# Values' projection of a three-sublayer decoder as four 128x128 products per job, copied out in four pieces of 64 partitions

## The chip, the core and the metric

The kernel runs on one core of one Trainium2 chip. TensorE (PE in the profile, its weight loads PEld), VectorE (DVE), ScalarE (ACT), GpSimd (POOL) and SyncE (SP, which issues transfers) each take their own list of instructions in order and meet at semaphores. The metric is the device time of one execution in microseconds (us).

## What is computed

A batch of 64 sequences of 64 tokens with 128 channels passes three sublayers, in float32: causal self-attention with 16 heads of 8 channels, cross-attention to a context of 96 channels followed by a two-layer network, and a rotary attention block with a mixture of experts (8 experts, the best 2 per token). Each attention needs the values, one product per token with a weight matrix:

```
v = jnp.einsum('bte,fe->btf', query, in_proj_weight)   # self: its third part, 128 -> 128
v = (y @ Wv + bv).reshape(B, M, NUM_HEADS, HEAD_DIM)   # cross: 96 -> 128
v = (x @ wv).reshape(B, S, HEADS, HEAD_DIM)            # rotary: 128 -> 128
out = jnp.einsum('bhqk,bhkd->bhqd', attn, v)
```

Query and key go the same way; the rest (layer norms, softmax, expert choice) stays as it is.

## The kernel before

The 4096 tokens are 8 tiles of 512 (SUB = 4 pieces of 128 tokens, that is 8 sequences). A tile times a sublayer is a **job**, so there are 24 jobs, in three kinds: SELF, CROSS and ROTARY. Each job has 4 **pairs** of sequences. `walk` lays out the order: for every pair, on TensorE, some steps of neighbouring jobs (`steps_at(n, p, 0)`), the attention product of the pair before (`attend`, L1223), the masks and scores of the next pair (`scores`, L1182 and L1195), the transposes of this pair's shifted scores (`transpose_scores`, L1207), and more steps (`steps_at(n, p, 1)`). VectorE takes the row maximum of the scores and subtracts it (`shift_scores`, L1395 and L1399), and divides the attention product by its last column (`normalise`, L1409 and L1411). ScalarE takes the exponential of the transposed scores out of PSUM (`exps`, L1254). There is one set of score banks, so the scores of a pair wait for the subtraction of the pair before.

The table `STEPS` says at which pair a step of a neighbouring job stands. The step `v`, the values of the next job, stands at pair 0 for SELF and CROSS jobs and at pair 1 for ROTARY ones. It is one step on TensorE (`values`, L1075) and one on ScalarE (`values_out`, L1300). Its product goes into one of the four PSUM banks of a ring, which most steps take in turn; a bank is free again when its reader has counted `ring_drained`.

Values are kept in `vbd`, two buffers by job parity. A column block of 18 holds two heads, each 8 channels and a one; head 2k is on partitions 0 to 63 (the keys of a sequence) and head 2k+1 on partitions 64 to 127, zeros elsewhere. So for each sequence b and each half q of the heads the product must land on the partitions of half q. Before the change `values` does this with TensorE itself: 16 products of 64 tokens by 64 weight columns, whose output goes to partitions 64q to 64q+63. `values_out` then copies each half of the partitions in one instruction of 512 elements, dense in PSUM and in runs of 8 in `vbd`.

After the last pair come the experts (`experts_pe` and the like, lines 816 to 928), about 175 us that the step `v` does not enter.

Of the kernel before, what the change touches and what calls it, by code (L numbers as in the profile page):

```python
# [26 lines left out]
ACT = mybir.ActivationFunctionType  # L27
AX = mybir.AxisListType

P = 128  # L30
BATCH, SEQ, E, CE = 64, 64, 128, 96
HEADS, D = 16, 8
TOKENS = BATCH * SEQ
TILE, SUB = 512, 4
# [129 lines left out]
for t, slots in MOVE_SLOTS.items():  # L164
    for name, slot in zip(MOVES, slots):
        n = JOB_OF[t, ROTARY] + 2
# [190 lines left out]
def _build(nc, ctx, a, out):  # L357
    def sb(name, shape, dt=F32):
        return ctx.enter_context(nc.sbuf_tensor(name, shape, dt))
# [50 lines left out]
    vbd = [sb(f"vbd{r}", [P, 2 * SUB * VW]) for r in range(2)]  # L410
# [65 lines left out]
    ring = [ctx.enter_context(nc.psum_tensor(f"ring{r}", [P, 512], F32)) for r in range(BANKS)]  # L476
# [576 lines left out]
    def _(pe):  # L1053
        mm = nc.tensor.matmul
# [13 lines left out]

        def values(ps_g, src, w):

            halves = w.rearrange("p (k q d) -> p q k d", q=2, d=D)
            for b in range(2 * SUB):
                for q in range(2):
                    o = ps_g[SEQ * q:SEQ * q + SEQ, b * SEQ:(b + 1) * SEQ].rearrange("p (k d) -> p k d", d=D)
                    last = mm(o, src[:, b * SEQ:(b + 1) * SEQ], halves[:, q], start=True, stop=True)  # L1075
            return last

        def drained(u):
# [7 lines left out]
        def use(name, n):  # L1086
# [54 lines left out]
            elif name in ("h0", "h1"):  # L1141
                k = int(name[1])
                last = mm(ps_g[:], w1[:, k * P:(k + 1) * P], oT[:], start=True, stop=True)  # L1143
            elif name == "ff":
                for s in range(SUB):
                    for k in range(2):
                        last = mm(ps_g[:, s * P:(s + 1) * P], h1T[:, k, s * P:(s + 1) * P], w2[:, k, :],  # L1147
                                  start=(k == 0), stop=(k == 1))
            elif name == "lg":
                for s in range(SUB):  # L1150
                    last = mm(ps_g[:, s * EXPERTS:(s + 1) * EXPERTS], hT[:, s * P:(s + 1) * P], w_r[:],
                              start=True, stop=True)
            elif name == "rk":
                rank = ps_g[:, 0:SUB * EXPERTS].rearrange("p (s e) -> p s e", s=SUB)
                mm(rank, const[:, C_LOW:C_LOW + P], sel[:], start=True, stop=False)
                last = mm(rank, ones[:], carried[:, 0:SUB, :], start=False, stop=True)
                if t in (TILES_A - 1, TILES - 1):
                    last = mm(ps_g[:, SUB * EXPERTS:(SUB + 1) * EXPERTS], ones[:], carried[:, SUB, :],
                              start=True, stop=True)
            elif name == "v":  # L1160
                src, w = {SELF: (xT, w_a[:, 2, :]), CROSS: (cT, w_x[0:CE, 2, :]), ROTARY: (xT, w_f[:, 2, :])}[kind]
                last = values(ps_g, src, w)
            else:
                w = {(SELF, "q"): w_a[:, 0, :], (SELF, "k"): w_a[:, 1, :], (CROSS, "q"): w_xqk[:, 0, :],
                     (CROSS, "k"): w_xqk[0:CE, 1, :], (ROTARY, "q"): w_f[:, 0, :], (ROTARY, "k"): w_f[:, 1, :],
                     (ROTARY, "qr"): w_f[:, 3, :], (ROTARY, "kr"): w_f[:, 4, :]}[kind, name]
                last = mm(ps_g[:], w, (cT if kind == CROSS and name == "k" else xT)[:], start=True, stop=True)  # L1167
# [78 lines left out]
    def _(act):  # L1246
# [46 lines left out]

        def values_out(u, n):
            act.wait_ge(ring_filled, u.filled())
            v = vbd[n % 2][:].rearrange("p (k c) -> p k c", c=2 * (D + 1))
            ps = ring[u.bank][:].rearrange("p (k c) -> p k c", c=D)
            for q in range(2):
                rows = slice(SEQ * q, SEQ * q + SEQ)
                last = nc.scalar.activation(v[rows, :, q * (D + 1):q * (D + 1) + D], ps[rows], ACT.Copy)  # L1300
            last.then_inc(ring_drained[u.bank], 1)

        def use(name, n):
# [32 lines left out]
            if name == "v":  # L1336
                values_out(u, n)
                return
# [325 lines left out]
```

## Time and profile before

| what | before |
|---|---|
| median of 3 runs | 647.15 us (640.95 to 647.58) |
| the profiled execution, own time | 645.74 us |
| its span in the profile | 643.8 us |
| PE busy | 574.3 us, 89% of the span |
| DVE busy | 469.2 us, 73% |
| ACT busy | 380.3 us, 59% |
| chain that ended last | PE 63%, DVE 18%, issue 7%, POOL 6%, DMA 3%, ACT 3% |

Busy time is a sum over stages that have different limits. The chain that ended last goes back from the last instruction, at each step to what released it; it says where a shorter instruction could shorten the span. Matmul ends in a profile are modelled, so the starts of neighbouring groups are the safer measure of what a step takes. A float32 product is recorded as two MATMUL rows, a float32 transpose as one.

### The profile page before, as it was taken

Reading aid. Unit: us, or ns where it says so; the run is one execution under the profiler, and the core shown is the slowest. Engines: PE = TensorE matmul, PEld = TensorE weight load, DVE = VectorE, ACT = ScalarE, POOL = GpSimd, SP = SyncE. Lnnn points to the kernel's source line nnn. Section 1 sums busy time; section 2 is a strip of 40 time slices with the busy share of each in tenths; the row PEclk is TensorE's granted clock in tenths of the full one; section 3 lists DMA queues with packets and bytes.
Section 4 is the critical chain, followed back from the end, with each engine's and each line's share of the span. In section 5 each row is a group of like instructions: output and inputs, shape, how many; then the busy total and the mean of one; then the engine's idle time right before and its main releaser. Section 6 shows DMA issues by size and latency. Waiting matters only on the chain.

```text
span 643.8 us, 29847 instructions
## 1 busy us (share of the span) xinstructions
PE 574.3 (89%) x12373; PEld 456.1 (71%) x12373; DVE 469.2 (73%) x1136; ACT 380.3 (59%) x759; POOL 262.4 (41%) x370
## 2 busy tenths in 40 slices
PE   3888899989999989799999989987699998999990
PEld 1556677767766766566766766665599998999990
DVE  4667788787878788779898989969865573343562
ACT  3545566656665666466667565543476666766750
POOL 6101111111122133246346475654347777754451
PEclk9799999999999999799999999987999999999995
DMA  4232413020100101001010100110123122332445
GB/s 130 68 106 66 129 36 106 28 85 4 48 4 19 40 13 32 26 16 53 13 45 32 36 20 28 36 35 11 43 75 89 56 88 76 110 99 66 134 143 175
DMA packets 45268, 38.98 MB, mean 61 GB/s; under 512 B 11553, under 2 KB 37729, under 8 KB 45137
## 3 DMA queue, kind: packets, MB, share of 16 engines
q1 hardware_dynamic: 36736, 24.22, 13.1%
q0 software_dynamic: 4320, 8.92, 4.2%
q10 hardware_dynamic: 4080, 3.93, 2.0%
q8 instruction: 101, 1.65, 1.1%
q14 instruction: 31, 0.25, 0.1%
HBM read 18.75 MB, written 12.01 MB: 48 GB/s over the span
## 4 chain that ended last, share of the span: by engine, by line
PE 63%; DVE 18%; issue 7%; POOL 6%; DMA 3%; ACT 3%; SPq 1%; POOLq 0%; DVEq 0%; ACTq 0%
PE ps_s L826 14%; PE ring L1207 9%; PE ring L834 7%; PE ring L1167 7%; PE ps_s L1195 6%; PE ring L1223 6%; DVE rmax L1395 5%; DVE shifted L1399 5%; PE ring L1066 3%; PE ps_s L1182 2%; PE ring L1075 2%; PE ring L1147 2%; DVE stats L1419 1%; PE ring L1143 1%; PE ring L816 1%
## 5 line engine op out<-in xcount | busy, mean ns | idle before, releaser
L1254 ACT ACTIVATE probsT<-ring 128x512 f32<-128x512 f32 x192 | 104.6, 594 | 132.9 <-PE ring L1207 132.3
L1395 DVE TENSOR_REDUCE rmax<-ps_s 128x16 f32<-128x1024 f32 x96 | 117.1, 1220 | 23.3 <-PE ps_s L1195 22.0
L1399 DVE TENSOR_TENSOR shifted<-ps_s,rmax 128x1024 f32<-128x1024 f32 x96 | 117.6, 1225 | 10.2 <-DVE rmax L1395 0.5
L1207 PEld LDWEIGHTS ring<-const,shifted 128*128 128x128 f32 x768 | 85.1, 144 | 42.9 <-issue 42.3
L1207 PE MATMUL ring<-const,shifted 128*128 128x128 f32 x768 | 108.8, 286 | 4.4 <-DVE room L1485 3.2
L1223 PEld LDWEIGHTS ring<-vbd,probsT 128*32 128x32 f32 x6144 | 63.9, 111 | 45.4 <-issue 28.3
L923 DVE TENSOR_TENSOR room<-room,ps_s 128x384 f32<-128x384 f32 x71 | 39.3, 554 | 76.0 <-PE ring L834 59.8
L790 POOL DMA_INDIRECT y_dram<-room x71 | 70.3, 990 | 53.0 <-DVE room L928 40.8
L1223 PE MATMUL ring<-vbd,probsT 128*32 128x18 f32 x6144 | 73.5, 187 | 10.4 <-issue 6.9
L826 PE MATMUL ps_s<-room 128*128 128x128 f32 x648 | 81.5, 276 | 1.3 <-issue 0.8
L826 PEld LDWEIGHTS ps_s<-room 128*128 128x128 f32 x648 | 76.7, 192 | 2.0 <-issue 1.5
L1601 POOL DMA_INDIRECT moved_dram<-moved,pos_i x56 | 55.7, 994 | 53.3 <-PE ps_s L1195 34.1
L1195 PE MATMUL ps_s<-room,qT 32*64 32x256 f32 x1536 | 67.6, 396 | 10.0 <-issue 5.6
L1536 POOL TENSOR_TENSOR pt<-mv,small 128x4 f32<-128x4 f32 x24 | 4.8, 201 | 173.3 <-DVE mv L1424 173.3
L834 PE MATMUL ring<-w_exp,room 128*128 x426 | 59.1, 275 | 0.5 <-DVE room L928 0.5
L867 ACT ACTIVATE room<-w_exp 128x768 f32 x54 | 45.3, 843 | 18.8 <-issue 18.3
L834 PEld LDWEIGHTS ring<-w_exp,room 128*128 128x128 f32 x426 | 53.2, 192 | 0.7 <-issue 0.7
L1300 ACT ACTIVATE vbd<-ring 64x512 f32<-64x512 f32 x48 | 30.4, 633 | 20.8 <-PE ring L1075 20.5
L1409 DVE RECIPROCAL rden<-ring 128x16 f32<-128x16 f32 x96 | 23.8, 248 | 22.8 <-PE ring L1223 22.1
L888 ACT ACTIVATE room<-ps_s 128x384 f32<-128x384 f32 x71 | 33.7, 474 | 2.8 <-PE ps_s L826 2.8
L1536 POOL TENSOR_TENSOR rstd<-pt,small 128x4 f32<-128x4 f32 x32 | 33.2, 1036 | 2.5
L1195 PEld LDWEIGHTS ps_s<-room,qT 32*64 32x64 f32 x1536 | 24.0, 134 | 13.5 <-issue 7.2
(189 smaller groups left out, 926.8 us busy)
## 6 DMA issues: line engine op xcount, KB each, us to landing
room<-kS SPq DMA_DIRECT2D x96, 64.0 KB
room<-moved_dram SPq DMA_DIRECT2D x71, 65.0 KB, 1.9
room<-y_dram ACTq DMA_DIRECT2D x10, 256.0 KB, 3.2
room<-in_x SPq DMA_DIRECT2D x8, 256.0 KB, 3.5
cin<-in_ctx SPq DMA_DIRECT2D x8, 192.0 KB, 2.9
w_exp<-in_L_ffn_wg SPq DMA_DIRECT2D x8, 192.0 KB, 3.1
w_exp<-in_L_ffn_wu SPq DMA_DIRECT2D x8, 192.0 KB, 2.9
w_exp<-in_L_ffn_wd SPq DMA_DIRECT2D x8, 192.0 KB, 3.2
```

Source lines behind the costliest of these rows:

```text
L790: G.indirect_dma_start(out=y_dram, in_=yb[r], in_offset=None, out_offset=bass.IndirectOffsetOnAxis(ap=xb[r].bitcast(I32)[:, E:E + 1], axis ...
L826: last = mm(bank[r][:, k * P:(k + 1) * P], w, xbT[r], start=True, stop=True)
L834: last = mm(y_bank[r], hh[r][:, k * P:(k + 1) * P], weights(e, W_DOWN + k * E, E), start=(k == 0), stop=(k == HC - 1))
L867: nc.scalar.activation(w_held[c % HELD], w, ACT.Copy).then_inc(w_copied, 1)
L1167: last = mm(ps_g[:], w, (cT if kind == CROSS and name == "k" else xT)[:], start=True, stop=True)
L1195: last = mm(ps_s[SEQ * b:SEQ * b + SEQ, g], qT[r][some, tok:tok + SEQ], kbd[r][some, :, tok:tok + SEQ], start=not causal, stop=True)
L1207: last = nc.tensor.transpose(ring[u.bank][:, k * P:(k + 1) * P], flat[:, c:c + P], ident)
L1223: last = mm(ring[u.bank][rows, c:c + 2 * (D + 1)], probsT[p % 2][:, k, rows], vbd[r][:, at:at + 2 * (D + 1)], start=True, stop=True)
L1254: nc.scalar.activation(probsT[p % 2][:, 4 * g:4 * g + 4, :], ring[u.bank][:].rearrange("p (k c) -> p k c", c=P), ACT.Exp, scale=SCALE)\
L1395: V.reduce_max(rmax[p % 2][:].rearrange("p (g k) -> p g k", g=GROUPS), ps_s, AX.X).then_inc(rmax_ready, 1)
L1399: V.tensor_tensor(shifted[p % 2][:].rearrange("p (g k) s -> p g k s", g=GROUPS), ps_s, rmax[p % 2][:].rearrange("p (g k) -> p g k", g=GROU ...
L1601: G.indirect_dma_start(out=moved_dram, in_=moved[b][:, k, s, :], in_offset=None, out_offset=bass.IndirectOffsetOnAxis(ap=pos_i[b][:, k, s: ...
```

## The change

TensorE multiplies each piece of 128 tokens (two sequences) by the whole 128 weight columns, with four products in place of 16. The output then has sequence b of the two on partitions 64b to 64b+63, and all heads in the columns. ScalarE sorts it: for each of b and q one instruction reads 64 partitions (4 pieces x 8 heads x 8 channels, 256 elements) and writes them to partitions 64q to 64q+63 of `vbd`. Two of the four pieces therefore write other partitions than they read.

```diff
         def values(ps_g, src, w):
 
-            halves = w.rearrange("p (k q d) -> p q k d", q=2, d=D)
-            for b in range(2 * SUB):
-                for q in range(2):
-                    o = ps_g[SEQ * q:SEQ * q + SEQ, b * SEQ:(b + 1) * SEQ].rearrange("p (k d) -> p k d", d=D)
-                    last = mm(o, src[:, b * SEQ:(b + 1) * SEQ], halves[:, q], start=True, stop=True)
+            for s in range(SUB):
+                last = mm(ps_g[:, s * P:(s + 1) * P], src[:, s * P:(s + 1) * P], w, start=True, stop=True)
             return last
...
         def values_out(u, n):
             act.wait_ge(ring_filled, u.filled())
-            v = vbd[n % 2][:].rearrange("p (k c) -> p k c", c=2 * (D + 1))
-            ps = ring[u.bank][:].rearrange("p (k c) -> p k c", c=D)
-            for q in range(2):
-                rows = slice(SEQ * q, SEQ * q + SEQ)
-                last = nc.scalar.activation(v[rows, :, q * (D + 1):q * (D + 1) + D], ps[rows], ACT.Copy)
+            v = vbd[n % 2][:].rearrange("p (s b k c) -> p b s k c", s=SUB, b=2, c=2 * (D + 1))
+            ps = ring[u.bank][:].rearrange("p (s k q d) -> p q s k d", s=SUB, q=2, d=D)
+            for b in range(2):
+                for q in range(2):
+                    last = nc.scalar.activation(v[SEQ * q:SEQ * q + SEQ, b, :, :, q * (D + 1):q * (D + 1) + D],
+                                                ps[SEQ * b:SEQ * b + SEQ, q], ACT.Copy)
             last.then_inc(ring_drained[u.bank], 1)
```

No step changes its place, and semaphores are counted as before; lines after the change stand two or three lower in number. On TensorE, at the first SELF job whose `v` stands ahead of another job's `oT` (transposes of the attention output `att`), the list before reads

```order
L1195 MATMUL ps_s<-room,qT 64x256 x8
L1207 MATMUL ring<-const,shifted 128x128 x8
L1075 MATMUL ring<-w_a,xT 64x64 x16
L1066 MATMUL ring<-const,att 128x128 x4
L1223 MATMUL ring<-vbd,probsT 32x18 x32
```

and in the changed kernel

```order
L1192 MATMUL ps_s<-room,qT 64x256 x8
L1204 MATMUL ring<-const,shifted 128x128 x8
L1072 MATMUL ring<-w_a,xT 128x128 x4
L1066 MATMUL ring<-const,att 128x128 x4
L1220 MATMUL ring<-vbd,probsT 32x18 x32
```

The 16 products became 4, between the same neighbours. On ScalarE, at the same place, before

```order
L1254 ACTIVATE probsT<-ring 128x512 x2
L1300 ACTIVATE vbd<-ring 64x64x8 x2
L1350 ACTIVATE oT<-ring 128x512
L1254 ACTIVATE probsT<-ring 128x512 x2
L1273 ACTIVATE xh<-room,shift,rstd 128x128 x4
```

and in the changed kernel

```order
L1251 ACTIVATE probsT<-ring 128x512 x2
L1297 ACTIVATE vbd<-ring 64x4x8x8 x4
L1348 ACTIVATE oT<-ring 128x512
L1251 ACTIVATE probsT<-ring 128x512 x2
L1270 ACTIVATE xh<-room,shift,rstd 128x128 x4
```

Two copies of 512 elements became four of 256, again with nothing else moved.

## Rows read from the trace of the kernel before

**Rows 1.** The page: busy time by engine, and the chain that ended last.
```profile
PE 574.3 (89%) x12373; PEld 456.1 (71%) x12373; DVE 469.2 (73%) x1136; ACT 380.3 (59%) x759; POOL 262.4 (41%) x370
...
PE 63%; DVE 18%; issue 7%; POOL 6%; DMA 3%; ACT 3%; SPq 1%; POOLq 0%; DVEq 0%; ACTq 0%
```

**Rows 2.** Groups by form: busy us, mean ns of one, idle before it.
```profile
L1300 ACT ACTIVATE vbd<-ring 64x512 f32<-64x512 f32 x48 | 30.4, 633 | 20.8 <-PE ring L1075 20.5
...
L1075 PE MATMUL ring<-w_a,xT 128*64 128x64 f32 x256 | 10.3, 237 | 0.1
```

**Rows 3.** Chain in order of time (start, us, what): first and last values step.
```profile
30.69 1.08 PE ring L1075 x32
...
347.64 1.08 PE ring L1075 x32
```

**Rows 4.** Timeline of PE (start, us, instruction) around a SELF values step.
```profile
127.15 1.09 PE L1207 MATMUL ring<-const,shifted 128*128 128x128 f32 x8
128.17 1.15 PE L1075 MATMUL ring<-w_a,xT 128*64 128x64 f32 x32
129.26 0.66 PE L1066 MATMUL ring<-const,att 128*128 128x128 f32 x4
129.84 0.74 PE L1223 MATMUL ring<-vbd,probsT 128*32 128x18 f32 x64
```

**Rows 5.** Timeline of PE where four plain products stand in that place.
```profile
165.05 1.09 PE L1207 MATMUL ring<-const,shifted 128*128 128x128 f32 x8
165.98 1.06 PE L1140 MATMUL ring<-w_a,oT 128*128 128x128 f32 x8
166.87 0.60 PE L1066 MATMUL ring<-const,cin 128*96 128x128 f32 x4
167.40 0.74 PE L1223 MATMUL ring<-vbd,probsT 128*32 128x18 f32 x64
```

**Rows 6.** Timeline of ACT behind the step of rows 4.
```profile
129.37 1.28 ACT L1300 ACTIVATE vbd<-ring 64x512 f32<-64x512 f32 x2 [0.38 <-PE ring L1075]
130.68 0.60 ACT L1350 ACTIVATE oT<-ring 128x512 f32<-128x512 f32 x1
131.88 1.08 ACT L1254 ACTIVATE probsT<-ring 128x512 f32<-128x512 f32 x2 [0.61 <-PE ring L1207]
```

**Rows 7.** Timeline of ACT: copies of 128 elements in a row.
```profile
418.10 1.28 ACT L1291 ACTIVATE moved<-hres,rstd 128x128 f32<-128x128 f32 x4 [1.11 <-POOLq L1541]
```

**Rows 8.** Timeline of DVE behind a CROSS values step that starts at 80.50.
```profile
82.96 0.26 DVE L1409 RECIPROCAL rden<-ring 128x16 f32<-128x16 f32 x1 [0.33 <-PE ring L1223]
...
83.77 1.23 DVE L1395 TENSOR_REDUCE rmax<-ps_s 128x16 f32<-128x1024 f32 x1 [0.23 <-PE ps_s L1195]
```

**Rows 9.** Chain at the first ROTARY values step.
```profile
200.70 1.11 PE ring L1075 x32
...
201.83 0.60 ACT vbd L1300
...
202.44 0.66 ACT vbd L1300
...
203.13 0.88 ACT xh L1273 x3
```

**Rows 10.** Timeline of PE: scores behind that ROTARY step.
```profile
202.68 0.69 PE L1195 MATMUL ps_s<-room,qT 32*64 32x256 f32 x16 [0.23 <-DVE shifted L1399]
```

**Rows 11.** Chain: two early stretches in which PE waits for nothing shown.
```profile
37.64 2.51 issue
...
72.05 1.86 issue
```

**Rows 12.** Timeline of PE after a wait, and the windows view there (us, busy, PEclk).
```profile
260.68 1.94 PE L1207 MATMUL ring<-const,shifted 128*128 128x128 f32 x8 [3.20 <-DVE room L1485]
...
267.40 1.09 PE L1207 MATMUL ring<-const,shifted 128*128 128x128 f32 x8
...
262.00:266.00 4.00, 4.00 (x73) 2.50 (x71) 2.48 (x9) 1.94 (x4) 0.00 (x0) 0.50 0.01 4
```

## The prediction, made before the changed kernel ran

> **What bounds the kernel now.** I read the page first: PE is busy 89% of the span and holds 63% of the chain that ended last, VectorE 18%, ScalarE 3% [rows 1]. So a shorter TensorE step can pay and a longer ScalarE step need not cost, but only place by place. I therefore looked in the chain in order of time for the 24 values steps. Eleven of them lie on it with PE before and behind them, the first at 30.69 us and the last at 347.64 us [rows 3]; a twelfth, at 200.70 us, is on it with ScalarE's copies behind it [rows 9]. The other twelve are off it: at that moment the chain runs through VectorE's subtraction, a norm's factors on GpSimd, or an early wait for data. Then I read the timelines of PE, ScalarE and VectorE around the steps to see how much each could move.
>
> **TensorE.** By the groups the old form is 256 recorded products of 237 ns mean in a kind of job, two rows for each of 16 products, with pairs of products side by side in the two halves of the array [rows 2]. Since ends are modelled I count from start to start. In a SELF place, from the start of the score transposes (127.15) to the start of the attention product (129.84) there are 2.69 us: 1.02 to the values step, 1.09 for it, 0.58 for the four transposes behind it [rows 4]. The trace of before also has the new form in such a place: L1140 is four products of 128 tokens by 128 columns, recorded as eight rows, with the same transposes ahead and four transposes behind. There the same distances are 0.93, 0.89 and 0.53, together 2.35 us (165.05 to 167.40) [rows 5]. So the step is worth 2.69 - 2.35 = 0.34 us: 0.20 in the products, 0.09 ahead of them and 0.05 behind, where the form of the products no longer changes from one group to the next. For CROSS jobs, with 96 input rows, I take the same: the old step takes 1.08 us on the chain in a SELF job (at 30.69) and in a CROSS job (at 347.64) alike [rows 3]. Where the attention product follows directly (the step at 30.69), only the 0.20 counts.
>
> Does VectorE let the gain through? Behind a CROSS step it waited 0.33 us for the attention product and 0.23 us for the scores [rows 8], so its next maximum can start about 0.33 us earlier. Behind a ROTARY step the scores wait 0.23 us for VectorE's subtraction [rows 10]; there nothing is won. Eight of the eleven steps, from 80.57 us on, sit in stretches where PE leads until VectorE or a transfer takes over: 8 x 0.34 = 2.7 us. The three early ones (0.20 + 2 x 0.34 = 0.88 us) stand among stretches of 2.51 and 1.86 us in which PE waits for nothing that the profile shows [rows 11]. Such a stretch may end at a fixed time and swallow what was won ahead of it, or may not: between 0 and 0.88 I take the middle, 0.4.
>
> **ScalarE.** It gets 48 more instructions. A pair of 512-element copies takes 1.28 us, the second starting 0.61 after the first [rows 6, 9]. No row has 256 elements over 64 partitions, nor a write to other partitions than were read. Bounds by the nearest rows: four copies of 128 elements, back to back, take 1.28 us [rows 7], so below, four pieces cost no more than the pair does now (+0); above, each piece costs as much as a 512-element one, 4 x 0.633 = 2.53 us (+1.25) [rows 2]. Halving the elements should save part of the 0.61 but not its fixed part. From 128 elements at 1.28 / 4 = 0.32 to 512 at 0.61, 256 lies at 0.32 + (0.61 - 0.32) / 3 = 0.42, so I take 4 x 0.42 = 1.67 us, +0.39 per job, as an estimate nearer the low end, since both ends of the line are rows.
>
> The Trainium skill, "ScalarE: Activation LUTs", section "What ACT_TABLE_LOAD costs", speaks against cutting a copy in pieces: an ACTIVATE with immediate scale and bias has a fixed 186 ns beside 0.833 ns per element, and neighbours overlap by some 93 ns. By its figures, as an estimate, four of 256 would take 4 x 399 - 3 x 93 = 1317 ns and two of 512 would take 2 x 612 - 93 = 1131 ns, so +0.19 us. The trace shows the pair at 1.28, without that overlap. With +0.19 in place of +0.39 the sum below would end 0.2 us lower.
>
> What hides the +0.39? In SELF and CROSS places ScalarE does the values, then the copy of `oT`, and then stands idle for 0.61 us until the score transposes come [rows 6]. Against the products those transposes keep their distance but for 0.05 us, so up to about 0.55 us more per job costs nothing. What is late next, past that, is the exponential, for which the next attention product waits. The ring bank is no limit: the values leave it at 129.37 + 1.28 = 130.65, and it is taken over by the second half of the next score transposes, whose first half lets ScalarE go on at 131.88 [rows 6], about 1 us later. In ROTARY places there is no such gap: the copies run straight into the layer norm's application [rows 9], which TensorE and the exponentials wait for. There the copies start 0.29 earlier (0.09 + 0.20) and take 0.39 longer, so what follows is 0.1 us late. Only the step at 200.70 is on the chain with this: +0.1 us. At the other seven the chain is on VectorE or GpSimd.
>
> **Sum.** -2.7 - 0.4 + 0.1 = -3.0 us. The profiled execution took 645.74 us, which gives 642.7. It lies 1.4 us under the median of the runs shown, 647.15, from which the same step gives 644.1. I say 643.4, the middle of the two, which is 3.0 us under a start of 646.4; the rivals are counted from there too.
>
> **Rivals.**
> *The gain stays hidden.* VectorE is busy 73% [rows 1], and if it takes over just behind each step, or stalls elsewhere take up the slack, perhaps a quarter of 3.0 us is left: 646.4 - 0.8 = 645.6. The 0.33 us that VectorE waits [rows 8] speaks against it. Also here: the new products keep the old distances, so that nothing is saved, which the 0.89 of rows 5 contradicts.
> *ScalarE becomes the limit, slower than before.* If a piece costs its upper bound, the step is 1.25 us longer. Past 0.55 us it delays the exponentials of SELF places, where the next attention product comes right behind: 8 jobs x 0.70 = 5.6 us; CROSS places have a longer TensorE step there and absorb it. At the ROTARY places whose margin is small, 1.25 - 0.29 = 0.96 at the one on the chain and about 0.5 at three others, 2.5 us. The gain of TensorE at the CROSS steps remains: six of the eight late ones, 2.0. Together +6.1 us: 646.4 + 6.1 = 652.5. It decides from about +0.75 us per job, a piece of (1.28 + 0.75) / 4 = 0.51 us: there SELF places lose 8 x 0.20 and the ROTARY one 0.46, together the 2.0 that the CROSS ones win. That a half-width copy should cost as much as a full one is what speaks against it.
> *The granted clock.* After PE waited 3.20 us, at 260.68, the granted clock is 0.50, its 1.2 GHz level rather than 2.4, and eight transposes take 1.94 us instead of 1.09 [rows 4, 12]; at 267.40 eight are back at 1.09, so the stretch costs half of 6.7, 3.4 us. If moved work removes such a stretch: 643.4 - 3.4 = 640.0; if it makes a new one, 646.8. The wait there ends with VectorE's add, which the change doesn't move, so I expect it to stay.
>
> **Chances and range.** Forecast 0.55; hidden 0.18; ScalarE 0.09; clock 0.18, two thirds of it downwards. The runs shown spread from 640.95 to 647.58 with nothing changed, about 1%, so a difference under 1% can't be told from none. Likeliest case alone: 640.5 to 645.5. The range reaches down to 640.95 - 3.4 = 637.5, and up to 650.5, past the hidden gain and the new slow stretch and short of the full ScalarE case, which leaves out less than 2 in 10. Faster by over 1% (under 640.7) needs a gained clock stretch or a gain on all 24 steps: 0.16. Slower by over 1% (over 653.6) needs the ScalarE case at more than its bound here: 0.06. Within 1%: 0.78.
>
> **What would show it.** In the changed kernel's timeline: the values step 0.89 us from start to start, and 2.35 us from score transposes to attention product; four copies in about 1.67 us; a remaining gap of some 0.2 us ahead of the exponentials in SELF places; ScalarE busier by about 24 x 0.39 = 9 us, and TensorE's rows for the step down from 768 to 192. The forecast is wrong if a piece takes over 0.51 us, if the exponentials come late in SELF places, if the attention product starts no earlier behind the step, or if the slow stretches lie elsewhere.

## The result, and the profile after

| | before | after |
|---|---|---|
| median on the same chip | 646.50 us (6 runs, 640.95 to 648.78) | 635.87 us (6 runs, 633.80 to 636.94) |
| profiled execution, its span | 645.74, 643.8 us | 635.84, 634.0 us |
| ratio, 95% interval | | 0.9857 [0.9817, 0.9897] |

The changed kernel is 1.4% faster, below the range's lower end of 637.5 us. Ratios here leave out runs over 1.5% above a kernel's fastest, while the medians in the tables are of all runs.

The page of the changed kernel, against [rows 1]: busy time by engine, the queue that fetches instructions, and the chain that ended last.

```profile
PE 567.7 (90%) x11797; PEld 453.7 (72%) x11797; DVE 467.2 (74%) x1136; ACT 387.8 (61%) x807; POOL 261.9 (41%) x370
...
q8 instruction: 96, 1.57, 1.0%
...
PE 63%; DVE 21%; issue 5%; POOL 4%; DMA 3%; ACT 3%; SPq 1%; POOLq 0%; DVEq 0%; ACTq 0%
```

TensorE lost 576 rows (768 to 192 for the step), ScalarE is 7.5 us busier, and the chain's share of "issue" fell from 7% to 5%. The same queue in the page of before held

```profile
q8 instruction: 101, 1.65, 1.1%
```

The timeline of PE in the SELF place of [rows 4], changed kernel (start us, us, instruction):

```profile
120.42 1.10 PE L1204 MATMUL ring<-const,shifted 128*128 128x128 f32 x8
121.35 1.05 PE L1072 MATMUL ring<-w_a,xT 128*128 128x128 f32 x8
122.24 0.60 PE L1066 MATMUL ring<-const,att 128*128 128x128 f32 x4
122.77 0.74 PE L1220 MATMUL ring<-vbd,probsT 128*32 128x18 f32 x64
```

From start to start 0.93, 0.89 and 0.53, together 2.35 us, as [rows 5] foretold. ScalarE at the same place, against [rows 6], and its group by form against [rows 2]:

```profile
122.44 1.63 ACT L1297 ACTIVATE vbd<-ring 64x256 f32<-64x256 f32 x4 [0.18 <-PE ring L1072]
124.10 0.60 ACT L1348 ACTIVATE oT<-ring 128x512 f32<-128x512 f32 x1
125.09 1.08 ACT L1251 ACTIVATE probsT<-ring 128x512 f32<-128x512 f32 x2 [0.40 <-PE ring L1204]
...
L1297 ACT ACTIVATE vbd<-ring 64x256 f32<-64x256 f32 x96 | 38.2, 398 | 17.0 <-PE ring L1072 16.1
```

Four pieces take 1.63 us, and ScalarE still stands idle for 0.40 us before the exponential.

The term that the forecast lacks shows in the view of waits, where PE's idle time is put down to "issue", that is to nothing the profile shows (line, releaser, us in total, times, longest). Before:

```profile
PE ring L1223 <- issue: 6.9, 13, 1.9
...
PE ps_s L1195 <- issue: 5.6, 4, 2.5
...
PE ring L1207 <- issue: 0.9, 1, 0.9
```

After:

```profile
PE ring L1220 <- issue: 5.0, 12, 0.5
```

Twelve waits of some 0.41 us ahead of an attention product are in both. What is gone are the five longer than 0.53 us in the attention stage, 7.95 us in all. In the timeline of PE before, with the wait in brackets:

```profile
40.14 0.42 PE L1195 MATMUL ps_s<-room,qT 32*64 32x256 f32 x1 [2.51 <-issue]
...
50.51 0.88 PE L1207 MATMUL ring<-const,shifted 128*128 128x128 f32 x6 [0.93 <-issue]
...
73.91 0.43 PE L1223 MATMUL ring<-vbd,probsT 128*32 128x18 f32 x27 [1.86 <-issue]
...
420.76 0.99 PE L1195 MATMUL ps_s<-room,qT 32*64 32x256 f32 x2 [2.10 <-issue]
421.69 1.97 PE L1207 MATMUL ring<-const,shifted 128*128 128x128 f32 x8
...
438.43 0.64 PE L1195 MATMUL ps_s<-room,qT 32*64 32x256 f32 x2 [0.55 <-issue]
```

VectorE's row maxima are a ruler: 96 starts in the same order in both kernels. At the last pair the changed kernel is 11.10 us ahead, in these moves:

| what | us |
|---|---|
| behind four of the five waits (-2.50, -0.94, -1.84, and -2.50 - 1.16 at job 22) | -8.9 |
| seven late values steps, -0.34 or -0.35 each and the last -0.43, with -0.12 beside it | -2.6 |
| moves between the early waits (-0.29, -0.35, -0.17) | -0.8 |
| the wait for VectorE's add near 260 us, 3.2 us before, 2.1 after, and the work behind it | -1.2 |
| the load of `cin` at the step of 128.17 | +1.9 |
| the rest: +0.2 at the start, +0.7 at job 21, small ones -0.3 | +0.5 |

The fifth wait, 0.55 us, doesn't show in the maxima. The four others, 7.40 us, count for 8.9, since the one at 420.76 had slow work behind it: eight transposes at 421.69 took 1.97 us there, where [rows 4] have 1.09. Of the 11.1 us the experts give 1.3 back, which leaves the span's 9.8.

### The profile page after: what moved, and what is told of

It reads as the page before. It is cut to its first block, busy times and chain, and to the rows that moved or that the text cites. A ratio compares the mean times of both kernels' runs of the same rounds, so it can differ in the third digit from the quotient of the medians.

```text
span 634.0 us, 28743 instructions
## 1 busy us (share of the span) xinstructions
PE 567.7 (90%) x11797; PEld 453.7 (72%) x11797; DVE 467.2 (74%) x1136; ACT 387.8 (61%) x807; POOL 261.9 (41%) x370
## 4 chain that ended last, share of the span: by engine, by line
PE 63%; DVE 21%; issue 5%; POOL 4%; DMA 3%; ACT 3%; SPq 1%; POOLq 0%; DVEq 0%; ACTq 0%
PE ps_s L826 14%; PE ring L1204 9%; PE ring L1164 8%; PE ring L834 7%; DVE rmax L1393 6%; PE ps_s L1192 6%; PE ring L1220 6%; DVE shifted L1397 5%; PE ring L1066 3%; PE ps_s L1179 3%; PE ring L1144 2%; DVE stats L1417 2%; PE ring L1140 2%; PE ring L1072 2%; PE ring L816 1%
## 5 line engine op out<-in xcount | busy, mean ns | idle before, releaser
L1192 PE MATMUL ps_s<-room,qT 32*64 32x256 f32 x1536 | 64.6, 397 | 5.1 <-DMA room<-kS 2.3
L1297 ACT ACTIVATE vbd<-ring 64x256 f32<-64x256 f32 x96 | 38.2, 398 | 17.0 <-PE ring L1072 16.1
L1179 PE MATMUL ps_s<-maskb,identb 32*64 32x256 bf16 (+1 forms) x1024 | 24.7, 263 | 8.9 <-DVE shifted L1397 7.6
```

The lines of the kernel that those rows point to most:

```text
L1192: last = mm(ps_s[SEQ * b:SEQ * b + SEQ, g], qT[r][some, tok:tok + SEQ], kbd[r][some, :, tok:tok + SEQ], start=not causal, stop=True)
```

## The experiments

**First batch: the products, the copies, or the list's length.** What can have removed waits on nothing? Queue q8 moved 101 packets of 16 KB before and 96 after. TensorE's own list holds 25838 instructions before and 24686 after, counted in the compiled programs (four for a float32 product, two for a transpose). Theory: TensorE fetches its list in pages of 256 instructions, one packet each, and the five waits are for pages. Rivals: the shorter step itself, or the layout of the copies.

`e1_narrow_new` keeps 16 narrow products but writes the new layout, with the four copies; the list is as long as before.

```diff
-            for s in range(SUB):
-                last = mm(ps_g[:, s * P:(s + 1) * P], src[:, s * P:(s + 1) * P], w, start=True, stop=True)
+            for b in range(2 * SUB):
+                s, i = divmod(b, 2)
+                for q in range(2):
+                    o = ps_g[SEQ * i:SEQ * i + SEQ, s * P:(s + 1) * P].rearrange("p (k q d) -> p q k d", q=2, d=D)[:, q]
+                    last = mm(o, src[:, b * SEQ:(b + 1) * SEQ], halves[:, q], start=True, stop=True)
```

> ScalarE's part alone: the 16 narrow products stay, but write the layout of the changed kernel, so that the four copies are needed. TensorE's list has 25838 instructions, as before. Theory P (pages): most of the 10.6 us came from stretches in which TensorE had no instructions, 7.9 us in five such waits before and none after; with the old list they come back, so 645 to 648 us, and five or so such waits at the places of before (37.6, 49.6, 72.1, 418.7 us). Theory L (layout, copies): the four copies free something on ScalarE or the buffer earlier; then this run keeps most of the gain, under 640 us. Theory S (steps): the gain is the 0.34 us per step and nothing else on TensorE; then about 646 us too, but the waits would not be what moved.

`e2_wide_old` has the four products with the two old copies, so it leaves out the sorting, and values stand in wrong places: it gives a time and is no version to use.

```diff
-            for b in range(2):
-                for q in range(2):
...
+            for q in range(2):
+                rows = slice(SEQ * q, SEQ * q + SEQ)
+                last = nc.scalar.activation(v[rows, :, q * (D + 1):q * (D + 1) + D], ps[rows], ACT.Copy)
```

> TensorE's part alone: four wide products, with the two old copies of 512 elements, which then put values in wrong places (the output is not the reference's). Theories P and S: as the changed kernel, 633 to 637 us, perhaps 0.3 us less, since ScalarE gets 0.3 us per job back but stands on the chain at one step only. Theory L: back to 643 us or more.

`e3_wide_pad` is the changed kernel with 12 small products ahead of each step's four, so the list has the old length; `e4_before_shift32` is the kernel before with 32 such products once, near its start, half a page.

```diff
         def values(ps_g, src, w):
+            for k in range(12):
+                mm(ps_g[0:QUARTER, 18 * k:18 * k + 18], src[:, 0:QUARTER], w[:, 0:18], start=True, stop=True)
```

> The changed kernel with 12 small float32 products (32 rows of 18 columns) ahead of the four, into the same bank, overwritten at once. They bring TensorE's list back to 25838 instructions, 64 per step as before, for about 0.25 us per step. Theory P: the page boundaries stand where they stood before, so the stalls of before come back: 643 to 647 us. Theory S: only the 0.25 us per step are lost on the 11 or 12 steps on the chain, 3 us: 638 to 640 us, with no wait for instructions.

> The kernel before with 32 small products, 128 instructions, ahead of a wait near the start where TensorE idles anyway. Every later page boundary then stands half a page earlier in the work. If what counts is where the boundaries stand against the bulk transfers (P, place), the waits for instructions move: other places and another time, most likely 638 to 645 us. If what counts is how many instructions a stretch needs (P, rate), waits of about 8 us in sum stay, at similar places, and 645 to 649 us. Theory S: 646 us and the same waits.

Measured, with the kernel before at 648.38 us on that chip:

| run | median us | ratio | waits over 0.53 us, sum |
|---|---|---|---|
| e1_narrow_new (10 runs) | 646.29 | 0.9968 [0.9937, 0.9999] | 3, 3.89 us |
| e2_wide_old (4) | 639.63 | 0.9830 [0.9755, 0.9906] | 0 |
| e3_wide_pad (4) | 657.49 | 1.0137 [1.0066, 1.0207] | 3, 2.77 us |
| e4_before_shift32 (10) | 649.77 | 1.0020 [0.9979, 1.0060] | 5, 4.44 us |

The copies are not the cause: the gain is there without them (e2) and nearly absent with them (e1). The products are. But e3 settles nothing: its small products all go to one group of output columns and take 0.87 us from start to start, so each step grew by 1.06 us. In the timeline of PE, e3:

```profile
129.18 0.93 PE L1072 MATMUL ring<-w_a,xT 128*32 128x18 f32 x24
130.05 1.16 PE L1074 MATMUL ring<-w_a,xT 128*128 128x128 f32 x8
```

In e4 the waits moved to other places; the same form near the start put off the first maximum by 3.7 us.

**Second batch: the duration apart from the list.** `e5_wide_pad4` spreads the padding over four column groups; `e6_eight` makes the product in eight pieces of 64 tokens by 128 columns; `e7_before_late` moves the experts' weight loads 12 pairs later in the kernel before, to thin out the transfers around the early waits; `e8_after` is the changed kernel again.

```diff
+            for k in range(12):
+                rows = slice(QUARTER * (k % 4), QUARTER * (k % 4) + QUARTER)
+                mm(ps_g[rows, 18 * k:18 * k + 18], src[:, rows], w[:, 0:18], start=True, stop=True)
```

> The changed kernel with 48 extra instructions per values step again, but the 12 small products now go to four groups of 32 output partitions, which the attention product shows to run side by side: 64 recorded rows in 0.67 us, so 24 in 0.25 us. (In e3 they all went to one group and took 0.7 us per step more than was lost anyway, 1.06 in all.) Theory P (TensorE waits for pages of its own instructions): the list is as long as before at each place, the waits return on most executions: 644 to 648 us. Theory S (durations alone): 12 x 0.25 = 3 us over the changed kernel: 638 to 641 us.

```diff
+            for b in range(2 * SUB):
+                s, i = divmod(b, 2)
+                last = mm(ps_g[SEQ * i:SEQ * i + SEQ, s * P:(s + 1) * P], src[:, b * SEQ:(b + 1) * SEQ], w,
+                          start=True, stop=True)
```

> Eight products of 64 tokens by 128 columns, into the layout of the changed kernel, with its four copies: 32 instructions per step in place of 64 or 16, but still in two halves of the output partitions, so the step should last about as long as the old one (16 products of 64 columns and 8 of 128 stream the same columns). Theory P by the number of instructions: two thirds of what the waits cost comes back from before, 639 to 642 us. Theory S: no gain, 645 to 648 us. If the waits depend on place alone, anything between 636 and 650.

```diff
-                m = n * SUB + p
-                if m < PIECES:
+                m = n * SUB + p - 12
+                if 0 <= m < PIECES:
```

> The kernel before, with the 24 loads of expert weights 12 pairs later (pairs 16 to 39 in place of 4 to 27; they are needed from pair 43). The early waits for instructions at 49.6 and 72.1 us stood beside such loads, with the transfer engines nearly full. If pages come late because bulk transfers are ahead of them, the sum of early waits falls (1 to 3 us) and the time too, unless the loads do the same harm later: 643 to 646 us. If the transfers have nothing to do with it: 646 to 648 us, waits at the same places.

> The changed kernel itself, beside the others on the same chip: by its first measurement 634 to 638 us, no wait for instructions over 0.55 us in the attention stage. If the waits are a matter of chance in each execution, one or two may show here too.

| run (before: 648.21) | median us | ratio | waits, sum |
|---|---|---|---|
| e5_wide_pad4 (10 runs) | 647.87 | 0.9990 [0.9943, 1.0038] | 6, 7.62 us |
| e6_eight (4) | 637.52 | 0.9842 [0.9768, 0.9916] | 2, 2.14 us |
| e7_before_late (4) | 651.62 | no interval | 4, 5.92 us |
| e8_after (4) | 639.21 | 0.9886 [0.9803, 0.9970] | 1, 1.37 us |

The timeline of PE in e6, the place of [rows 4]:

```profile
121.83 1.09 PE L1206 MATMUL ring<-const,shifted 128*128 128x128 f32 x8
122.86 1.09 PE L1073 MATMUL ring<-w_a,xT 128*64 128x128 f32 x16
123.88 0.66 PE L1066 MATMUL ring<-const,att 128*128 128x128 f32 x4
124.47 0.74 PE L1222 MATMUL ring<-vbd,probsT 128*32 128x18 f32 x64
```

That is 2.64 us from start to start, against 2.69 before: almost nothing of the shorter step is left, and yet the time is that of the changed kernel. So the shorter step isn't the main cause. In e7 the wait at 51 us stayed with the transfer engines 4% busy from 48 to 52 us, against 58% before, so the bulk weight loads are not its cause; the wait at 74 us did go. Of the wait at 41 us, which stayed too, e7 says nothing, since other transfers keep the engines 62% busy from 36 to 40 us. In e5 the list is as long as before again and the gain is gone, though each step is also 0.51 us longer than in the changed kernel (0.17 longer than before), up to 11 x 0.51 = 5.6 us that belong to the padding. Its step in the timeline of PE:

```profile
129.18 0.38 PE L1073 MATMUL ring<-w_a,xT 128*32 128x18 f32 x24
129.49 1.16 PE L1075 MATMUL ring<-w_a,xT 128*128 128x128 f32 x8
```

**Third batch: place, and a shorter list.** `e9_after_shift32` is the changed kernel with the half-page shift of e4. The other two make the attention product from 16 products of 64 rows in place of 32 of 32 rows, which shortens the list by 6144.

```diff
-                for quarter in range(4):
-                    rows = slice(QUARTER * quarter, QUARTER * quarter + QUARTER)
-                    at = (2 * p + quarter // 2) * VW + c
+                for b in range(2):
+                    rows = slice(SEQ * b, SEQ * b + SEQ)
+                    at = (2 * p + b) * VW + c
```

> The changed kernel with the 128 extra instructions of e4 near the start, in time that TensorE idles: the same number of instructions at each later place, every page boundary half a page earlier in the work. Theory N (the number of instructions per stretch of work decides how often a page is late): still no more than one or two waits for instructions, 635 to 641 us. Theory B (the changed kernel was only lucky in where its boundaries stand): waits of 4 to 8 us appear, 641 to 648 us.

> The kernel before, untouched in the values, but with the attention product in 16 products of 64 output rows per pair in place of 32 of 32 rows: 64 instructions per pair fewer, 6144 in all (19694 in place of 25838), so some 77 pages in place of 101. The product itself may take longer (fewer groups side by side: 0.67 us per pair now, at most about 0.9). Theory N: hardly any wait for instructions is left, so 638 to 642 us if the product keeps its time, up to 650 if it takes 0.2 us more on half of the 96 pairs; the sum of waits in the profile tells in either case (under 1 us against some 8). Theory B: waits as before, at other places.

> Both: the changed kernel with the attention product in halves (18542 instructions, some 72 pages). If waits for instructions were what the change removed, little is left for the halves to win, and they cost or save what the product itself takes: 632 to 642 us. If N holds and the product keeps its 0.67 us, this is the fastest of all, 632 to 636 us.

| run (before: 648.72) | median us | ratio | waits, sum |
|---|---|---|---|
| e9_after_shift32 (10 runs) | 647.05 | 0.9991 [0.9945, 1.0037] | 3, 4.58 us |
| e10_before_halves (4) | 657.24 | 1.0188 [1.0079, 1.0296] | 0 |
| e11_after_halves (4) | 656.05 | 1.0129 [1.0014, 1.0244] | 0 |

With fewer instructions for the same work the waits vanish in both kernels, and of the difference between the two 1.2 us is left by the medians (the intervals overlap). The product itself is slower in that form, 1.04 us from start to start in e10 where [rows 4] have 0.67 for the product that follows there:

```profile
129.46 1.11 PE L1223 MATMUL ring<-vbd,probsT 128*64 128x18 f32 x32
130.50 0.69 PE L1195 MATMUL ps_s<-room,qT 32*64 32x256 f32 x16
```

Over 96 pairs that costs more than the waits did. e9 lost the gain, but 3.7 us of it lie at the start.

**Fourth batch: the place of the page ends alone.** The same shift with the small products spread over four column groups, half a page (32 products) and a whole page (64), in both kernels; their outputs are overwritten unread; `g1` to `g3` add a quarter (16) and three quarters (48).

```diff
+        for k in range(32):
+            rows = slice(QUARTER * (k % 4), QUARTER * (k % 4) + QUARTER)
+            mm(ring[3][rows, 18 * (k // 4):18 * (k // 4) + 18], const[:, rows], const[:, 0:18], start=True, stop=True)
```

> The changed kernel with 32 small products more near its start, spread over the four column groups so that they run side by side (an estimate from the spread padding of the earlier run, 24 rows in 0.38 us: 64 rows take about 1 us). They move every later instruction of TensorE by 128 places in its list, half a page of 256. Place theory (what counts is where a page of the list ends among the work): the waits without a shown cause come back and the time goes to 643 or more, as with the 32 products in one group, 647.05 less 3.7. Number theory (what counts is how many instructions the stage has): as the changed kernel, 636 to 640, plus at most 1 us. Chance: 645 and more only if the start itself is late again.

> As before with 64 products, 256 instructions, a whole page: each page ends at the same work as in the changed kernel. Place theory: 636 to 641 (the changed kernel plus the filler's own 1 to 2 us). Number theory: the same. If this run is at 645 or more, it is neither place nor number but the filler at the start.

> The kernel before with the 32 spread products, half a page. Place theory: the five waits, 7.95 us in the profiled execution, go or move; a time under 643 is possible, and their places must change. Number theory: four or five waits at other places and about 647 to 649, since the list has as many instructions for the same work.

> The kernel before with 64 spread products, a whole page. Place theory: the waits stand ahead of the same work as before (near 40, 50, 74 and 420 us, a little later), and the time is the kernel before plus 1 to 2 us. Number theory: some four or five waits, at places not tied to those of before, 647 to 649.

> The kernel before with 16 spread small products near its start: every later instruction of TensorE stands 64 places later in the list, a quarter of a page. Place theory: the waits must stand at instruction numbers of remainder 193 or 194 by 256 again, so ahead of other work than in the kernel before; the time may be anything from 640 (no waits) to 653. Number theory: 647 to 649, as the kernel before.

> As the run before with 48 products, three quarters of a page. Place theory: again remainder 193 or 194, other work, 640 to 653; if one of the four quarters of the kernel before (0: 648, 1/4, 1/2: 652, 3/4) is at 642 or less, a shift of the list alone gives most of what the change gave beyond its shorter step. Number theory: 647 to 649.

> The changed kernel with 16 spread products, a quarter of a page. Place theory: between the unshifted list (636 to 640) and the half page (646), with any waits at remainder 193 or 194; a time of 642 or more says that the unshifted place was a lucky one. Number theory: 636 to 640.

Ten runs each; the kernel before took 648.94 us beside f1 to f4 and 646.55 beside g1 to g3:

| shift, pages | before: median, ratio, waits | after: median, ratio, waits |
|---|---|---|
| 1/4 | 648.00, 0.9981 [0.9941, 1.0021], 6 of 7.09 us | 642.59, 0.9927 [0.9885, 0.9970], 5 of 4.93 us |
| 1/2 | 652.26, 1.0059 [1.0011, 1.0107], 6 of 5.68 us | 645.61, 0.9906 [0.9848, 0.9965], 5 of 7.45 us |
| 3/4 | 647.60, 1.0030 [0.9988, 1.0072], 2 of 3.17 us | |
| 1 | 647.64, 1.0006 [0.9958, 1.0053], 5 of 6.16 us | 639.83, 0.9911 [0.9872, 0.9950], none |

The half-page shift of the changed kernel brings waits back at the places where e9 has them. Timeline of PE, f1:

```profile
44.14 1.03 PE L1204 MATMUL ring<-const,shifted 128*128 128x128 f32 x8 [1.11 <-issue]
...
50.35 0.83 PE L1137 MATMUL ring<-w_a,oT 128*128 128x128 f32 x6 [1.30 <-issue]
...
77.79 1.13 PE L1192 MATMUL ps_s<-room,qT 32*64 32x256 f32 x9 [2.45 <-issue]
```

and e9:

```profile
46.43 0.82 PE L1204 MATMUL ring<-const,shifted 128*128 128x128 f32 x6 [1.11 <-issue]
...
52.09 0.94 PE L1137 MATMUL ring<-w_a,oT 128*128 128x128 f32 x7 [0.75 <-issue]
...
80.65 1.13 PE L1192 MATMUL ps_s<-room,qT 32*64 32x256 f32 x9 [2.72 <-issue]
```

They are the same three instructions of the list, numbers 1217, 1473 and 3010, some 2 us apart in time: a place in the list, not a moment. So it is in all runs. Laid against the compiled lists, all 61 waits over 0.53 us in the attention stage (before and the experiments) stand at an instruction whose number leaves 193 or 194 by 256. (One wait of 0.58 us in the experts' stage doesn't; it stands ahead of the same product before and after.) With a shift the remainder stays and the work ahead of which it lies changes; with the whole page f4 waits 1.97 us at number 1218, just where e1 and e5 wait 1.97 us at 962. The pages account for the queue too: some 62 instructions ahead of the program would put its ends there, and the whole part of (list + 62) / 256 is 101 before, 96 after, 98 in e6, 97 in f2, 101 in g2, 77 in e10 and 72 in e11, which are the packet counts, as in the other runs. (Any number from 18 to 81 would give the same counts: they fix the 256, and the remainders the place.)

The traces also hold the time of each packet, and there the waits show directly. Take each packet as bringing the page after the one that TensorE is then entering: in none of the 1913 page ends of all runs does a page's first product start less than 2.18 us after the start of its packet. The five waits of before end 2.41, 2.69, 2.31, 2.69 and 2.61 us after the packets that start at 37.73, 47.81, 71.60, 418.07 and 435.82 us. At the 61 waits the packet starts, by the median, 3.49 us after TensorE entered the page before, at all other ends 0.96 us after it. So TensorE waits where its packet starts late, or where it is through a page quickly: at 438.43 us in the kernel before the packet came after 1.09 us, but the page ahead of it lasted only 3.15.

What follows. That the long waits are for pages of the list is shown. That place counts for the waits is shown by the waits that come back in f1, e9 and g3 with no work of the walk changed. What place costs in time is less sure: over the runs that the ratios keep, the changed kernel's medians are 639.8 us at a whole page, 642.6 at a quarter and 643.6 at half a one, but the ratios of all three overlap, and f1's first maximum stands 1.0 to 1.7 us later than in the unshifted kernel. Place alone did not make the gain: the kernel before comes to 647.6 or more at each shift. At the same shift, over the same runs, the changed kernel is ahead by 10.6 (the first result) and 8.8 (e8) with no shift, and by 5.4, 7.4 and 7.8 us with one. No version is shown to beat it: e6's median lies 1.7 us under that of e8, but the runs of the two overlap.

## Why the prediction was wrong

**The step on TensorE: right.** 2.35 us, 0.89 for the products, 0.34 less than before, as read from [rows 5]. In e6, where only the form differs, it is 2.64, which shows that the saving is that of the four-product form.

**What VectorE lets through: nearly right.** Of the eight late steps seven moved the maxima behind them by 0.34 us and kept it. Two steps off the chain (at jobs 9 and 14) won 0.34 and lost it again within a job, as the forecast had it for those off the chain. The eighth, at 128.17 us, ran into a load, in the timeline of PE after:

```profile
128.32 1.09 PE L1066 MATMUL ring<-const,cin 128*96 128x128 f32 x4 [2.28 <-DMA cin<-in_ctx]
129.34 1.06 PE L1220 MATMUL ring<-vbd,probsT 128*32 128x18 f32 x64
```

and before

```profile
134.44 0.64 PE L1066 MATMUL ring<-const,cin 128*96 128x128 f32 x4 [1.32 <-DMA cin<-in_ctx]
135.01 0.74 PE L1223 MATMUL ring<-vbd,probsT 128*32 128x18 f32 x64
```

The wait for `cin` is 2.28 us where before it was 1.32, and the work behind it ran slower (the transposes 1.09 in place of 0.64, the attention product 1.06 in place of 0.74), with a granted clock of 0.57 in that stretch, near the 1.2 GHz level. Windows of it after (us, busy of each engine, PEclk before the last two):

```profile
128.00:132.00 4.00, 3.68 (x89) 2.51 (x90) 0.95 (x3) 0.65 (x2) 1.27 (x1) 0.57 0.01 4
```

Together +1.86 us: 0.96 of wait and 0.90 of slow clock. The forecast had no term for a load that becomes the limit when the work before it moves up.

**ScalarE: right.** 1.63 us against 1.67, idle time left 0.40 against some 0.2, and 7.5 us more busy time against 9. No piece comes near 0.51 us, so the slow rival falls. At the first ROTARY step the four copies start 1.65 us ahead of the norm where the pair started 1.30 ahead [rows 9]: +0.35, of which 0.29 is paid by the earlier products, near the +0.1 given. The Trainium skill, "ScalarE: Activation LUTs", section "What ACT_TABLE_LOAD costs", has 186 ns and 0.833 ns per element for an ACTIVATE with immediate scale and bias, by which 256 elements are estimated at 399 ns; the mean here is 398 ns. Its overlap of 93 ns between neighbours the trace doesn't show here: four start 0.41 us apart.

**The early steps, and the waits on nothing: the step that failed.** The prediction said of the early steps that they "stand among stretches of 2.51 and 1.86 us in which PE waits for nothing that the profile shows", that such a stretch "may end at a fixed time and swallow what was won ahead of it, or may not", and gave the middle, 0.4 us. The stretches did neither: they went. With the wait of 0.93 us between them that is 5.3 us in the maxima, and 0.8 more in the moves between. For the late wait at 420.76 us, 2.10 us long and on the chain of before, the sum had no term at all; with the slow work behind it, it gave 3.7 us. These are waits for a page of TensorE's own list, 8.9 us together, and the change takes 1152 instructions from the list and moves every page end behind the first values step. A row that pointed there stood in the page of before, 101 packets on the queue named "instruction", and the forecast didn't read it. What is left of the walk's gain without them, 11.1 - 8.9 = 2.2 us, lies near the 3.0 predicted, in part by luck: it holds 1.2 us won at the wait near 260 us and 1.9 lost at `cin`, neither of which the forecast had.

The Trainium skill, "Runtime: NRT & Kernel Launch", section "Instruction fetch mechanics", says that an engine's instructions come in blocks of 256 while the current one runs. The remainders and the packet counts agree. It also says that crossing such a boundary is mostly hidden; here five crossings of a hundred cost 7.95 us in one execution, over 1% of the time.

**The rivals.** Hidden gain: the shorter step was not hidden, but e6 shows that it decided little. The granted clock as the reason for a time below 640.7: its mean over 24 to 468 us is 0.98 before and 0.97 after, so no. Single stretches did move, as above: the slow work behind 420.76 us went with its wait, and a slow stretch came at 128 us.

**What stays open.** Why a packet starts late at one place and in time at another: transfers alone don't explain it, since the one at 418.07 us before starts 4.2 us after TensorE entered the page ahead with the transfer engines 4% busy from 413 to 418 us, and the wait at 51 us stays in e7. And how the 5.4 to 10.6 us divide between fewer instructions, better places and the shorter step: at half a page the changed kernel waits longer in its profiled execution than the kernel before (7.45 us against 5.68) and is still 7.4 us ahead, so one profiled execution can't carry that division.

## What to carry to other kernels

A step of many small products costs its time and also its instructions: when the profile puts long waits on TensorE down to nothing, see whether they lie a whole number of 256 instructions apart in its list, and look at the packets of the instruction queue. Here the change that shortened the list was worth more than the microseconds that it saved in the step, and a mere shift of the list brought waits back. A comparison of two kernels that differ in the number of instructions is therefore safer with one or two shifted versions of each.

## What the runs showed of the hardware

- TensorE's long waits without a releaser in the attention stage: all 61 at remainder 193 or 194 by 256 of the instruction number, 0.54 to 2.72 us each. Which of the ends wait changes from execution to execution: the same kernel had none in one and one of 1.37 us in another (the changed kernel, e8).
- In all runs a page's first product starts 2.18 us or more after the start of the page's packet; 57 of the 61 waits end 2.18 to 2.98 us after it.
- Such a wait can cost more than its length: in f1 the one that ends at 311.19 us takes 2.05 us and the maxima behind it move by 3.87 against the changed kernel, with a granted clock of 0.65 in the stretch behind it:

```profile
312.00:316.00 4.00, 4.00 (x21) 3.14 (x20) 1.75 (x15) 1.74 (x4) 2.63 (x7) 0.65 0.01 4
```

- Small products into one group of output columns, 24 rows, take 0.87 us from start to start and lengthen the step by 1.06 (e3); spread over four groups the same 24 take 0.31 and lengthen it by 0.51 (e5).
- Products of 64 rows by 18 columns take 1.04 us for the work that products of 32 rows do in 0.67 (e10).
